# Sixteen heads of a block scored in one step of TensorE, and one more step between shift and exponential in the first attention

## The diff under test

The scores of a block's two halves are issued together in the even step: four matmuls, each on 32 rows of its own, into the four banks of `S`. They wait until VectorE has read both halves of the block before. `scored` is still counted once for each half. `le` is 2 in both attentions, so that in the first one exponential, transposes and weighing come one step later than before.

```diff
-    le = 2 if affine else 1
+    le = 2
     lt, lo = le + 1, le + 2
...
-            def scores(i, s, first, last):
-                n = units * i + s
-                b, g = divmod(s, 2)
-                if g == 0:
-                    pe.wait_ge(kept, done(place(*prepared(i, b, first, last))))
-                    pe.wait_ge(spread, done(BODY * i + b))
-                pe.wait_ge(emptied, done(n - 2))
-                for p in range(2):
-                    rows = slice(64 * g + 32 * p, 64 * g + 32 * p + 32)
-                    ins = nc.tensor.matmul(S[:, s % 2, p, :], qk[rows, b % 2, 0, :], kx[rows, b % 2, :, :],
-                                           start=True, stop=True)
-                ins.then_inc(scored, 1)
+            def scores(i, b, first, last):
+                pe.wait_ge(kept, done(place(*prepared(i, b, first, last))))
+                pe.wait_ge(spread, done(BODY * i + b))
+                pe.wait_ge(emptied, done(units * i + 2 * b - 1))
+                for g in range(2):
+                    for p in range(2):
+                        rows = slice(64 * g + 32 * p, 64 * g + 32 * p + 32)
+                        ins = nc.tensor.matmul(S[:, g, p, :], qk[rows, b % 2, 0, :], kx[rows, b % 2, :, :],
+                                               start=True, stop=True)
+                    ins.then_inc(scored, 1)
...
             def turn(i, first, last):
                 for s in range(units + (lo + 2 if last else 0)):
                     n = units * i + s
-                    if s < units:
-                        scores(i, s, first, last)
+                    if s < units and s % 2 == 0:
+                        scores(i, s // 2, first, last)
```

## The program it belongs to

```python
x = x + jnp.tanh(g_xattn[0]) * _L0_xattn_ref(_layernorm(x, axis=-1), ctx_768, ...)
x = x + jnp.tanh(g_ffn[0]) * _L0_ffn_ref(...)
x = x + jnp.tanh(g_xattn[1]) * _L1_xattn_ref(_layernorm(x, axis=-1), ctx_768, ...)
...
# inside each attention, B = 32, Nq = Nkv = 128, H = 16, D = 8
attn = jnp.einsum('bhqd,bhkd->bhqk', q, k) * scale
attn = jnp.clip(attn, -CLAMP, CLAMP)      # the second attention only
attn = jax.nn.softmax(attn, axis=-1)
x = jnp.einsum('bhqk,bhkd->bqhd', attn, v).reshape(B, Nq, Cq)
return x @ Wo + bo                        # biases in the second attention only
```

## Where the time went without the edit

| what | value |
|---|---|
| time, median of 3 runs | 2612.99 us (2612.64 to 2617.13) |
| the profiled execution: own time, span | 2624.23 us, 2622.5 us |
| busy share of the span: PE, DVE, ACT, POOL | 84%, 65%, 45%, 38% |
| mean granted clock of TensorE | 0.866 |
| scores of the first attention (first and last shift starts) | 24.9 to 309.3 us |
| scores of the second attention (first and last start) | 698.5 to 957.4 us |

### Profiler output for the unedited kernel

The page is one execution under the profiler, slowest core; times in us unless marked ns, Lnnn a source line. Parts: engine busy times, 40 slices in busy tenths (PEclk is TensorE's granted clock), DMA queues, the critical chain, the costliest instruction groups (busy, mean ns, idle before and its releaser), DMA issues. The chain is left out here.

```text
span 2622.5 us, 48392 instructions
## 1 busy us (share of the span) xinstructions
PE 2192.9 (84%) x16587; PEld 1608.2 (61%) x16587; DVE 1693.1 (65%) x5161; ACT 1187.5 (45%) x2392; POOL 1003.7 (38%) x1262
## 2 busy tenths in 40 slices
PE   6989773999399979997799999979967888788595
PEld 4656552999266656664588788856634444665474
DVE  5778851444599977874466566656659888148563
ACT  3555511666155543221355555536645555224242
POOL 1111136333366655883133333320026565215233
PEclk8889966999599999997799999989977777568698
DMA  7000141111400000001000000000000000310213
GB/s 259 7 8 5 24 81 52 46 46 44 158 8 7 4 2 1 1 1 26 16 5 6 8 6 5 3 1 1 1 10 11 15 12 9 101 56 9 65 48 120
DMA packets 67315, 84.39 MB, mean 32 GB/s; under 512 B 9306, under 2 KB 54972, under 8 KB 66084
## 3 DMA queue, kind: packets, MB, share of 16 engines
q1 hardware_dynamic: 61480, 70.79, 9.1%
q0 software_dynamic: 5632, 10.94, 1.3%
HBM read 55.61 MB, written 26.79 MB: 31 GB/s over the span
## 5 line engine op out<-in xcount | busy, mean ns | idle before, releaser
L1638 POOL TENSOR_TENSOR L_pr<-L_pr,L_rc 128x992 f32<-128x992 f32 (+1 forms) x128 | 130.7, 1042 | 315.0 <-DVE L_rc L1692 315.0
L517 ACT ACTIVATE L_pT<-L_T 128x512 f32<-128x512 f32 x256 | 146.5, 602 | 79.1 <-PE L_T L600 76.9
L600 PEld LDWEIGHTS L_T<-sec_const,L_pr 128*128 128x128 f32 x1024 | 118.6, 148 | 99.8 <-issue 64.8
L1677 DVE TENSOR_REDUCE L_mx<-L_S 128x8 f32<-128x992 f32 (+1 forms) x128 | 82.3, 684 | 147.6 <-PE L_S L1838 147.6
L527 ACT ACTIVATE L_pr<-L_pr 128x1024 f32<-128x1024 f32 x128 | 136.7, 1068 | 81.7 <-DVE L_pr L436 76.3
L600 PE MATMUL L_T<-sec_const,L_pr 128*128 128x128 f32 x1024 | 161.0, 294 | 2.7 <-ACT L_pT L517 0.6
L590 PE MATMUL L_S<-L_kx,L_qk 32*128 32x512 f32 x512 | 151.6, 686 | 10.3 <-issue 4.1
L358 POOL TENSOR_TENSOR L_pr<-L_pr,L_mx 128x1024 f32<-128x1024 f32 x64 | 121.4, 1896 | 92.3 <-DVE L_mx L432 92.3
L612 PE MATMUL L_O<-L_pT,L_V 128*32 128x128 f32 x2048 | 144.7, 287 | 0.0
L616 PE MATMUL L_O<-L_pT,L_units 128*32 128x128 f32 x2048 | 144.6, 287 | 0.0
L351 POOL TENSOR_TENSOR L_kx<-L_qk,sec_const 128x512 f32<-128x512 f32 x64 | 66.6, 1040 | 200.5 <-ACT L_V L509 200.5
(11 more groups left out here) (574 smaller groups left out, 6265.0 us busy)
## 6 DMA issues: line engine op xcount, KB each, us to landing
conv_Tz<-kpad SPq DMA_DIRECT2D x8, 1024.0 KB, 5.6
sec_f<-in_sec_f SPq DMA_DIRECT2D x1, 6692.0 KB, 21.0
L_ctxT<-in_ctxT SPq DMA_DIRECT2D x32, 192.0 KB, 2.5
tile_in<-L0f_blank SPq DMA_DIRECT2D x1, 5200.0 KB, 30.7
L0f_xg<-tile_in SPq DMA_DIRECT2D x80, 65.0 KB, 1.8
sec_f<-in_sec_f SPq DMA_DIRECT2D x1, 4630.0 KB, 14.3
xnT<-tile_out SPq DMA_DIRECT2D x8, 512.0 KB, 6.9
xn<-tile_out SPq DMA_DIRECT2D x8, 512.0 KB, 7.6
```

Source lines behind the costliest of these rows:

```text
L517: nc.scalar.activation(pT[:, m % 2, 4 * half:4 * half + 4, :], T[:, slot(i, key, last), :].rearrange("p (j t) -> p j t", j=4), ACT.Identit ...
L600: ins = nc.tensor.transpose(T[:, slot(i, ("t", m, half), last), j * P:(j + 1) * P], pr[:, m % 4, 4 * p + h, :], C.ident)
L1638: ins = nc.gpsimd.tensor_tensor(pr[:, s % 4, :, cols], pr[:, s % 4, :, cols], rc[:, s % 2, j, :].unsqueeze(2).to_broadcast([P, 8, w]), ALU ...
L1677: nc.vector.tensor_reduce(mx[:, s % 2, j, :], S8[:, :, cols], AX.X, ALU.max).then_inc(vec.done, vec.one())
```

## Expected

The prediction took TensorE, with VectorE close behind, to bound both attentions, and VectorE to set the floor after the change. Gains of 25 us in the first and 3 us in the second sum to 28 us: 2585 us, range 2555 to 2612 us.

## On the chip

Run time went down by 1.8%.

The kernel with the change takes 2568.23 us (median of 4 runs, 2566.88 to 2569.32) against 2613.82 us of the kernel before, measured beside it. The ratio is 0.9823 with a 95% interval of 0.9806 to 0.984: 45.6 us less. The profiled execution took 2569.32 us, its span is 2567.6 us.

The account below looks back on a forecast made before the run.

Parts of the forecast that it names:

- the extra step was priced only as a drain of some 3 us: First attention: one more step to drain at its end, some 3 us, counted among the deductions from 41 us.
- Merged scores take 1.05 to 1.25 us of TensorE off a block: Both attentions: four row groups side by side save about 1.05 to 1.25 us per block, at most 67 to 80 us.
- Not all of it can arrive, VectorE sets the floor: First attention: VectorE's passes stay; at 93% busy its 229 us make about 247 us, so 41 us at most.
- The next scores wait for both halves, but division and reciprocal cover them: Both attentions: no spare step for a bank pair, but VectorE's 0.95 us reciprocal and 0.59 us division cover the scores.
- The prediction's way to a slower kernel: VectorE idle for each block's scores: second attention pays up to 36 us, first gains nothing, about 2649 us; chance slower 0.14.
- 25 us for the first attention and 3 us for the second: Gains counted per attention: 25 us after deductions in the first, 3 of 13 us left in the second; sum 28 us.
- The 41 us: First attention: the most it could gain, with VectorE's 229 us at 93% busy making about 247 us.
- lockstep, clock and drain: First attention: lockstep, a lower granted clock (0.89) and some 3 us of drain take part of 41 us, leaving 25 us.

## Afterwards

### Why the prediction was right in direction and short in size

The main cause of the measured 45.6 us is the extra step ahead of the exponentials in the first attention, not the merged scores: with that step alone, and the scores as before, the kernel took 2589.4 us, a ratio of 0.9872, which is 33 of the 46 us (27 to 40 by its interval); with the merged scores alone it took 2604.4 us, a ratio of 0.9938, 16 us (10 to 22). On top of the extra step the merged scores gave another 13 us by the ratios, 21 us by the medians.

**What bounds the kernel there.** The prediction said TensorE, with VectorE close behind, because TensorE was busy for 258.65 of 288 us. That held for a block away from the normalisations, which took 7.37 us with VectorE standing for its scores. But part of that busy time was slow clock: with the extra step alone the same matmuls kept TensorE busy for 240.27 us at a granted clock of 1.00, where it had been 0.89. Seven times in the stage, each time behind a normalisation, VectorE had stood 2.5 to 5.7 us for late scores, and a share of busy time read over the whole stage didn't show these stops.

**The step that failed: the extra step was priced only as a drain of some 3 us.** The sum gave the gain to the shorter scores and left out what the extra step does for ScalarE. In the kernel before, ScalarE's program had the exponential, which waits for VectorE's subtraction of the step just before, ahead of the copies out of PSUM. When VectorE normalised tokens twice per turn, the subtraction came late, ScalarE stood (76.3 us in the stage), the copy of the transposed tokens stood behind it, TensorE stood 2.9 us for that copy, ran the next 10 us at a clock of 0.51 (the 1.2 GHz level), and VectorE waited over 4 us for scores. With the extra step ScalarE's wait was 3.1 us, and the first attention 36.9 us shorter; about 5 of these are a single stop of TensorE of 4.05 us, halfway through the stage, for which the profile names no wait. The drain itself was priced rightly: what lies between the attentions took 3.2 us more. Moving the exponential behind the copies, with nothing else changed, made the first attention 23.4 us shorter (ratio 0.9904), and four blocks with a normalisation among them took 32.0 us, against 37.5 before and 31.9 with the extra step; moving weighing and division alone gave the kernel nothing (ratio 1.0018). So the block on ScalarE is shown to be the cause of the stops at the normalisations. How much of each stop was the wait itself and how much the slow clock behind it was not separated.

**Merged scores take 1.05 to 1.25 us of TensorE off a block: right, at its lower end.** Eight records took 1.14 us where four had taken 1.13, and keeping the two halves apart made it 2.32. Against the kernel with the extra step alone, TensorE's busy time in the first attention fell from 240.27 to 207.64 us, 1.02 us for each of 32 blocks. The Trainium skill, in "TensorE: Matmul & The Clock Gate", Part 3, measured speedup, has four row tiles of 32 rows and 512 columns at 3.07 times. The trace here shows four groups against two, and twice the records in the same time, so it agrees that the groups overlap; no run here has a single group.

**Not all of it can arrive, VectorE sets the floor: right.** A block away from the normalisations fell from 7.37 to 6.72 us, which is VectorE's own work: two steps of a maximum and a subtraction, the reciprocal, the division and the residual. A maximum over half of the scores made the first attention 23.1 us shorter still. Keeping the halves apart, which made TensorE busy for 33 us more in the first attention, cost 15.3 us there and 4.4 us in the second. The Trainium skill, "TensorEngine Tiling (Array Packing)", PSUM Bottleneck, says that after tiling the evacuation of PSUM may become the bottleneck; the trace agrees, with VectorE, which reads the scores from PSUM, busy for 94% of the stage.

**The next scores wait for both halves, but division and reciprocal cover them: right, but only with the extra step.** In the changed kernel VectorE's waits for scores in the first attention are 9.3 us, 7.6 of them the opening one. Without the extra step the division stood elsewhere, each block exposed the scores (1.23 us in one block of its trace; a block away from the normalisations took 8.0 to 8.2 us), VectorE waited 45.0 us, and the first attention gained 7.7 us. The prediction's way to a slower kernel was that VectorE would stand still for each block's scores; it did, in the kernel that lacks the step, but not in the second attention, whose order had the step already.

**The sizes.** Counted were 25 us for the first attention and 3 us for the second; the traces show 48.8 and 10.7, and 5.1 us given back between them. The 41 us named as the most that the first attention could give were exceeded: they stood on VectorE's 229 us at a share of 93%, 247 us, and it became 226.18 of 240 us, 94% (the trace of before, 11 us above its median, may add to the difference). 16 of the 41 us were then taken off for lockstep, clock and drain. VectorE's waits for scores shrank to 9.3 us, and the clock rose to 0.97 instead of falling. In the second attention, VectorE's waits for scores (20.7 us, 13.8 of them the opening one) went down to 14.5 us (13.6 the opening one), and a block away from the normalisations fell from 7.4 to 6.7 us; 6.3 of its 10.7 us were still there with the two halves kept apart, so they come from scoring both in one step and not from the four groups side by side. That the forecast of 2585 us missed by only 17 us is in part luck: its 28 us were counted for the merged scores, which gave 13 to 21 us, and the rest came from the step that it had priced as a small loss.

### What to carry to other kernels

On an engine that runs in program order, an instruction that waits for a late producer holds up all that stands behind it; give it a step of slack, or put it behind the copies that others wait for, before shortening anybody's work. Read the stops where a periodic extra task (here a normalisation) meets the pipeline, by the single waits in the timeline, not by the busy share of a stage, which a slow clock can fill. When both buffers are refilled in one go, see that the engine that reads them has other work between its last read and the next one.

### What the runs showed of the hardware that was not expected

- TensorE's busy share did not tell its clock. In the kernel before it stood for 2.87 us, waiting for a copy, and then, busy for all of the next 10 us, ran at 0.51. The changed kernel had it less busy, 25.30 of 30 us in one stretch of the first attention, at a clock of 1.00:

```profile
200.00:230.00 30.00, 25.30 (x386) 18.51 (x385) 28.89 (x50) 18.38 (x33) 5.17 (x5) 1.00 0.01 2
```

- TensorE stood once for 4.05 to 4.30 us, halfway through the first attention, with no wait that the profile names, in the traces of three kernels: the one before, the one with the merged scores alone and the one with the exponential moved. The other five traces have no such stop there. Its cause stays open.

- Four row groups writing into four banks cost no more time than two into two: 1.14 us against 1.13.
